# A graph layer's group of 18 edge columns: six instead of five fetched by matmuls, the transposes split among the fetches

## The chip, the cores and the metric

The kernel runs on one core of one Trainium2 chip. The time is device microseconds of one execution; several executions give a median. Lower is better. A profiled execution also has a span, from its first to its last instruction.

## What is computed

Four graph layers run one after another on 3125 nodes of 64 features and 103125 edges that are sorted by their target node; each ends with a layer norm over the old features plus the layer's result. The change concerns the first, a graph attention layer with two heads. Cut to what matters:

```python
h_edge = ((atom[src] + bond) @ W).reshape(-1, H, D)
h_node = (atom @ W).reshape(-1, H, D)
el = einsum('ehd,hd->eh', h_edge, attn_l)
er = einsum('nhd,hd->nh', h_node, attn_r)
s = leaky_relu(el + er[dst], 0.2)
ex = exp(s - segment_max(s, dst)[dst])
alpha = ex / segment_sum(ex, dst)[dst]
h = segment_sum(h_edge * alpha[..., None], dst).mean(axis=1)
```

The kernel never forms `h_edge`: it weighs and sums `atom[src] + bond` and projects the sums of the nodes.

## The kernel before

The edges lie in 128 partitions of 810 columns each, so that every partition holds 810 consecutive edges. The columns are worked through in 45 groups of G = 18 columns. For each group the features of the 18 x 128 source nodes come into one of U = 5 slots of `ring` in two ways.

**By GpSimd.** `gather_group` (line 517) issues one indirect DMA a column (line 521) for the first GP = 18 - C columns of the group; in the first layer C was 5, so 13 columns. A slot's indices (and the group's bond features) are loaded by SyncE (`load_indices`, line 371) as soon as the weighted sum of the group five before has begun (`slot_free`).

**By TensorE.** The last C columns are fetched by matmuls. A node's number is split into a quotient and a rest modulo 5: 125 partitions of the features, split into three bf16 terms, hold 25 nodes each (five tiles `a` of five nodes). VectorE makes one-hot tiles from the quotients (`hot_tile`, line 1047, the instruction at line 1050), three groups in flight, from rows that SyncE broadcasts (`load_srow`, line 385). `fetch(g, q)` (line 756) then issues 15 matmuls a column (5 tiles x 3 terms, line 768), into one PSUM bank a column; q = 0 takes three columns and q = 1 two (`PARTS`, line 52). VectorE picks one of the five candidates of each edge with one copy (line 1074) and four predicated copies (line 1075) a part; the predicate `mask` is copied by ScalarE.

**The attention.** When the 18 columns of a group are there, VectorE adds the bond features (`add_bond`, line 1099, the instruction at line 1107). TensorE transposes the 18 columns two at a time in nine fp32 transposes (`turn`, line 774, line 784) into three PSUM banks (7, 5 and 6, `turn_ps`, line 251); ScalarE copies them out in three copies (`copy_turned`, line 626, line 630); TensorE multiplies them by the attention vectors (`dots`, 9 products that the profile shows as 18, line 796). VectorE makes the logits (lines 1127 to 1139), ScalarE the exponentials and the weighted rows (`weigh_rows`, line 605; line 620, 18 multiplications a head), and VectorE sums them along the partition (`sum_weighed`, line 1176, line 1191, 36 instructions a group). Between these sums the same loop puts the next one-hot tiles and picks (`fetch_steps`, line 1142). SyncE stores the summed rows.

**The order of the work** is written out by hand on each engine. TensorE fetches groups 0 and 1, transposes group 0 and takes its products; then for every g:

```python
fetch(g + 2, 0)
turn(g + 1)
fetch(g + 2, 1)
dots(g + 1)
```

VectorE runs `logits(g + 1)`, `add_bond(g + 2)`, `sum_weighed(g)`, where the sum of g begins only when the first part of the fetch of g + 3 is there; its one-hot tiles are those of g + 4, its picks those of g + 3. ScalarE runs `weigh_rows(g)`: the exponentials of g, head 0's 18 multiplications, then the three copies of g + 1's transposes, then head 1's 18 multiplications. GpSimd issues the gathers of group after group. In the first layer it also fetches the edge starts between group 0 and group 1 and scatters node terms between group 1 and group 2.

Of the kernel before, what the change touches and what calls it, by code (L numbers as in the profile page):

```python
# [22 lines left out]
BF16 = mybir.dt.bfloat16  # L23
# [6 lines left out]
D = 64  # L30
P = 128
J = 810
EP = P * J
NP = 125
NK = N // NP
G = 18
U = 5
# [8 lines left out]
CH = [65, 64, 64, 65]  # L46
CHUNKS = [(0, 6), (6, 13), (13, 19), (19, 25)]
STORES = 16 * len(CHUNKS)
C = [5, 7, 7, 7]
CM = max(C)  # L50
GP = [G - c for c in C]
PARTS = [[(0, (c + 1) // 2), ((c + 1) // 2, c)] for c in C]
NT = 5
# [28 lines left out]
def gnn(nc, x, src, src_t, dst, attr3, attr64, w0, attn_l, attn_r, gamma, beta,  # L82
        w1, mu, inv_sigma, bias1, w3, att_src, att_dst, bias3, out):
    with ExitStack() as ctx:
# [20 lines left out]
        ring = ring_big[:, 0:U * G * D].rearrange("p (s j f) -> p s j f", s=U, j=G)  # L105
# [3 lines left out]
        wz = sb("wz", [P, 4, 65 * (G + 1)])  # L109

        pseudo = wz[:, :, :].rearrange("p a c -> p (a c)")[:, 0:3 * J].rearrange("p (j d) -> p j d", d=3)
        before_loops = ring_big[:, U * G * D:]
# [4 lines left out]
        spare_big = sb("spare_big", [P, 4, 65 * (G + 1)])  # L117
# [7 lines left out]

        def hot_shape(l):

            return (C[l], P + 2) if l == 0 else (1, C[l] * P)

        def hot_column(l, g, a, c):  # L130

            return hot(l, g)[:, a, c, 0:P] if l == 0 else hot(l, g)[:, a, 0, c * P:(c + 1) * P]

        def hot(l, g):

            rows, pitch = hot_shape(l)
            n = NT * rows * pitch // 2
            i = g % HR
            space, o = wz[:, :, :].rearrange("p a c -> p (a c)"), i * n
            if l and i == 2:  # L140
                space, o = before_loops if l == 1 else spare_big[:, :, :].rearrange("p a c -> p (a c)"), 0
            return space[0:NP, o:o + n].bitcast(BF16).rearrange("p (a c e) -> p a c e", a=NT, c=rows)

        ends = rows_big[0:NP, 0:NK * 256]
        er_mx = sb("er_mx", [P, 2 * J + 2 * (J + 1)])
# [41 lines left out]
        ident = sb("ident", [P, P])  # L187
# [6 lines left out]
        xt = sb("xt", [NP, NK, D])  # L194
# [50 lines left out]
        ps = ctx.enter_context(nc.psum_tensor("ps", [P, 8, 512], F32))  # L245
# [4 lines left out]

        def turn_ps(b):

            return ps[:, (7, 5, 6)[b], 0:6 * D]

        dots_ps = ps[:, 7, 6 * D:6 * D + 2 * G]

# [34 lines left out]
        bond_added, turned, turn_copied, dots_ready = (sem(n) for n in (  # L291
            "bond_added", "turned", "turn_copied", "dots_ready"))
# [11 lines left out]
        fetched = [[sem(f"fetched{l}_{q}") for q in range(2)] for l in range(4)]  # L304
# [31 lines left out]
        for l in range(4):  # L336
            BATCH0.append(BATCHES[-1][-1][1] if BATCHES else 0)
            BATCHES.append([])
            n = BATCH0[-1]
# [380 lines left out]
        def _(pe):  # L720
# [7 lines left out]
            for a in range(2):  # L728
                last = nc.tensor.transpose(pb[0][:, (2 + a) * D:(3 + a) * D], w1a[:, a * 128:(a + 1) * 128],
                                           ident[0:D, 0:D])  # L730
            for k in range(4):
                last = nc.tensor.transpose(pb[0][0:D, (4 + k) * D:(5 + k) * D], w1a[:, k * D:(k + 1) * D], ident[0:D, 0:D])
# [6 lines left out]
            for v in range(4, 6):  # L739
                last = nc.tensor.matmul(pb[1][:, v * D:(v + 1) * D], attb[0:D, v, :], w3t[:, :], start=True, stop=True)  # L740
            last = nc.tensor.matmul(pb[1][:, 6 * D:6 * D + 2], w0t[:, :, :].rearrange("p a f -> p (a f)"),
                                    attb[:, 0:2, 0], start=True, stop=True)
# [3 lines left out]
            for b in range(NK):  # L746
                last = nc.tensor.matmul(pt[1][0:NP, b:b + 1], sel[:, b::NK], ones[:, 0:1], start=True, stop=True)
# [3 lines left out]
            for l in range(4):  # L751
# [1 line left out]
                stride = ROWW[l] // units  # L753
                pe.wait_ge(split_ready[l], 1)

                def fetch(g, q):

                    if g >= NG:
                        return
                    if q == 0:  # L760
                        pe.wait_ge(hot_ready[l], g + 1)
                    if g:
                        pe.wait_ge(filled[l], fills(g - 1, q))
                    c0, c1 = PARTS[l][q]
                    for c in range(c0, c1):
                        for a in range(NT):
                            for t in range(3):
                                last = nc.tensor.matmul(  # L768
                                    ps[:, BANK0[l][q] + c - c0, 0:NB * D], hot_column(l, g, a, c),
                                    split(l)[:, t, a * NB:(a + 1) * NB, :].rearrange("p b f -> p (b f)"),  # L770
                                    start=(a == 0 and t == 0), stop=(a == NT - 1 and t == 2))
                    last.then_inc(fetched[l][q], 1)

                def turn(g):

                    if g >= NG:
                        return
                    pe.wait_ge(bond_added, g + 1)
                    if g:
                        pe.wait_ge(turn_copied, g * 3)  # L780
                    for b in range(3):
                        for c in range(3):
                            j = 6 * b + 2 * c
                            last = nc.tensor.transpose(turn_ps(b)[:, c * P:(c + 1) * P],
                                                       ring[:, g % U, j:j + 2, :].rearrange("p j f -> p (j f)"),
                                                       ident[:, :])
                        last.then_inc(turned, 1)

                def dots(g):

# [9 lines left out]
                if l == 0:  # L800
                    for g in range(2):
                        fetch(g, 0)
                        fetch(g, 1)
                    turn(0)
                    dots(0)
                    for g in range(NG):
                        fetch(g + 2, 0)
                        turn(g + 1)
                        fetch(g + 2, 1)
                        dots(g + 1)  # L810
                else:
                    for g in range(NG):
                        fetch(g, 0)
                        fetch(g, 1)
# [5 lines left out]
                for k in range(units):  # L820
                    tail = row_slot(l, NG - 1)[:, G - 1, k * stride:k * stride + ch]
                    last = nc.tensor.transpose(pb[0][0:ch, k * P:(k + 1) * P], tail, ident[:, :])
# [3 lines left out]
                if l == 1:  # L826
                    for k in range(4):
                        last = nc.tensor.matmul(pb[1][:, 0:D], carry_t[0:D, k, 0:P], w1t[:, k, :],
                                                start=(k == 0), stop=(k == 3))
                else:  # L830
                    for k in range(units):
                        last = nc.tensor.transpose(pb[1][:, k * stride:k * stride + ch], carry_t[0:ch, k, 0:P],
                                                   ident[0:ch, 0:ch])
                        if l in SOFT:
                            last = nc.tensor.transpose(pb[1][:, k * stride + 65:k * stride + 66], mc[0:1, k, 0:P],
                                                       ident[0:1, 0:1])
                last.then_inc(carry_back, 1)
                pe.wait_ge(carry_ready, l + 1)
                for b0, b1 in bank_blocks(l):
                    if rounds >= 4:  # L840
                        pe.wait_ge(corr_copied, rounds - 3)
                    for b in range(b0, b1):
                        last = nc.tensor.matmul(pa[rounds % 4][0:NP, (b - b0) * w:(b - b0 + 1) * w],
                                                sel[:, b::NK], carry[:, 0:w], start=True, stop=True)
# [56 lines left out]
        def _(dve):  # L901
            v = nc.vector
# [144 lines left out]
            def hot_tile(l, g, a):  # L1047

                rows = hot_shape(l)[0]
                return v.tensor_scalar(hot(l, g)[:, a, :, 0:C[l] * P // rows],  # L1050
                                       srow16(l, g).rearrange("n (c e) -> n c e", c=rows),
                                       nid5[:, a:a + 1], None, ALU.is_equal)

# [523 lines left out]
```

## Time and profile before

| | us |
|---|---|
| median of 3 runs | 3410.73 (3409.43 to 3413.14) |
| the profiled execution | 3393.39 |
| its span | 3391.6 |
| first layer's groups in it, from the first matmul fetch to the last bond addition | 123.56 to 878.66 |

Engines: PE is TensorE's matmuls, PEld its weight loads, DVE VectorE, ACT ScalarE, POOL GpSimd, SPq the queue of SyncE. "125x320 bf16 x45" is 45 matmuls; a busy time of several lines joined together counts overlaps once. "<-issue" is idle time in which the engine waited for nothing that the profile shows. A span of a matmul reaches beyond the start of the next one, since they are pipelined, so the pace is read from start to start.

### The profile page before, as it was taken

The page shows a single profiled execution, that of the slowest core. Times are in us where ns is not written, and L with a number is a line of the kernel's source. Part 1 is how long each engine was busy: PE and PEld are TensorE (multiplying, and loading weights), DVE is VectorE, ACT ScalarE, POOL GpSimd, SP SyncE. Part 2 cuts the span into 40 slices and gives each one's busy share as a digit, 9 for nine tenths or more (in the row PEclk, how much of TensorE's full clock was granted, in tenths as well). Part 3 has the DMA queues.
Part 4 walks back from the last instruction along what each step waited for, and adds up shares of the span by engine and source line. Part 5 has one row for each costly group of instructions (what it writes and reads, how often), then busy time and mean ns, then how long its engine had stood idle before and what let it go on. Part 6 is the DMA issues. An engine that isn't in the chain of part 4 may idle for free.

```text
span 3391.6 us, 58388 instructions
## 1 busy us (share of the span) xinstructions
PE 2781.9 (82%) x19376; PEld 2018.1 (60%) x19376; DVE 2514.4 (74%) x8030; ACT 1363.4 (40%) x5553; POOL 2276.6 (67%) x2256
## 2 busy tenths in 40 slices
PE   2499888888539888888855999999982899999983
PEld 1377666666436666666635666666662566666763
DVE  6589888888666888877884466666675588888886
ACT  1267666666407787777771000000000133233332
POOL 6777777777437666666624777777756777777743
PEclk9999888999659999999985999999995999999995
DMA  8145444444213555555543233333331233333321
GB/s 218 38 129 166 143 141 138 147 136 141 92 41 90 183 190 175 182 173 172 181 175 89 57 79 79 84 84 76 82 90 29 61 80 87 85 78 86 86 66 41
DMA packets 169190, 379.02 MB, mean 112 GB/s; under 512 B 77699, under 2 KB 102515, under 8 KB 157238
## 3 DMA queue, kind: packets, MB, share of 16 engines
q1 hardware_dynamic: 87782, 290.46, 23.2%
q0 software_dynamic: 81104, 84.82, 14.1%
q8 instruction: 152, 2.49, 0.3%
q14 instruction: 152, 1.25, 0.1%
HBM read 155.32 MB, written 219.59 MB: 111 GB/s over the span
## 4 chain that ended last, share of the span: by engine, by line
PE 27%; DVE 17%; issue 7%; POOL 3%; DMA 1%; DVEq 0%; ACT 0%; SPq 0%; POOLq 0%
PE ps L768 27%; DVE ring_big L1075 4%; DVE rows_big L1191 3%; DVE rows_big L1216 2%; POOL rows_big L555 2%; DVE rows_big L1284 2%; DVE wz L1050 1%; DVE spare_big L1284 1%; POOL er_edges L532 1%; DVE spare_big L1050 1%; DVE ring_big L1074 0%; DMA xw<-quot_tab 0%; DMA rows_big<-run_tab,end_i 0%; PE ps L883 0%; DMA run_tab<-spare_big 0%
## 5 line engine op out<-in xcount | busy, mean ns | idle before, releaser
L521 POOL DMA_INDIRECT ring_big<-x_tab,idx x1485 | 1451.2, 977 | 652.2 <-issue 423.5
L768 PE MATMUL ps<-gauss,wz 125*128 125x320 bf16 x6300 | 871.9, 301 | 104.6 <-DVE wz L1050 103.6
L768 PEld LDWEIGHTS ps<-gauss,wz 125*128 125x128 bf16 x6300 | 613.9, 98 | 361.6 <-issue 81.8
L521 POOL DMA_INDIRECT ring_big<-in_x,idx x585 | 593.3, 1014 | 180.6 <-issue 178.0
L768 PE MATMUL ps<-spare_big,wz 125*128 125x320 bf16 x3375 | 516.1, 316 | 100.7 <-DVE wz L1050 100.7
L1075 DVE COPY_PREDICATED ring_big<-mask,ps 128x192 f32<-128x192 uint8 (+2 forms) x1440 | 548.1, 381 | 11.4 <-DVE rows_big L1191 0.6
L1191 DVE SCALAR_TENSOR_TENSOR rows_big<-rows_big,wexp 128x65 f32<-128x65 f32 x1860 | 467.0, 278 | 85.8 <-issue 74.1
L768 PE MATMUL ps<-er_mx,wz 125*128 125x320 bf16 x3150 | 444.8, 304 | 84.9 <-DVE wz L1050 84.9
L768 PEld LDWEIGHTS ps<-spare_big,wz 125*128 125x128 bf16 x3375 | 346.7, 104 | 251.7 <-issue 81.4
L620 ACT ACTIVATE rows_big<-ring_big,wexp 128x64 f32<-128x64 f32 x1890 | 462.3, 335 | 0.0
L768 PE MATMUL ps<-gauss,spare_big 125*128 125x320 bf16 x3150 | 436.8, 301 | 25.0 <-DVE ring_big L1075 16.0
L640 ACT ACTIVATE rows_big<-ring_big,gauss 128x64 f32<-128x64 f32 x1620 | 390.0, 333 | 130.7 <-DMA run_tab<-rows_big 100.5
L768 PEld LDWEIGHTS ps<-er_mx,wz 125*128 125x128 bf16 x3150 | 310.6, 99 | 218.8 <-DVE wz L1050 61.0
L768 PEld LDWEIGHTS ps<-gauss,spare_big 125*128 125x128 bf16 x3150 | 307.2, 98 | 154.1 <-DVE spare_big L1050 17.1
L1216 DVE SCALAR_TENSOR_TENSOR rows_big<-rows_big,neg,ring_big 128x64 f32<-128x64 f32 x810 | 224.0, 276 | 225.8 <-PE ps L768 220.1
L1050 DVE TENSOR_SCALAR wz<-xw,nid 125x896 bf16<-125x896 int16 (+1 forms) x675 | 344.8, 518 | 36.3 <-DMA xw<-quot_tab 36.3
L609 ACT ACTIVATE wexp<-wexp_in 128x72 f32<-128x72 f32 (+1 forms) x90 | 22.4, 248 | 723.5 <-DVE wexp_in L1139 723.5
L596 ACT COPY mask<-place 128x35 uint8<-128x35 uint8 (+1 forms) x180 | 36.9, 211 | 631.8 <-DVE ring_big L1075 590.2
L1284 DVE SCALAR_TENSOR_TENSOR rows_big<-rows_big,keep 128x256 f32<-128x256 f32 x525 | 250.5, 477 | 44.9 <-DVEq L1275 36.3
L555 POOL DMA_INDIRECT rows_big<-run_tab,end_i x100 | 128.0, 1280 | 205.9 <-DMA run_tab<-spare_big 100.1
L768 PE MATMUL ps<-er_mx,ring_big 125*128 125x320 bf16 x1575 | 223.9, 305 | 36.0 <-DVE ring_big L1050 25.4
L640 ACT ACTIVATE spare_big<-ring_big,gauss 128x64 f32<-128x64 f32 x810 | 195.0, 334 | 60.0 <-DMA run_tab<-spare_big 48.2
(261 smaller groups left out, 2293.9 us busy)
## 6 DMA issues: line engine op xcount, KB each, us to landing
run_tab<-rows_big SPq DMA_DIRECT2D x30, 2304.0 KB, 7.6
run_tab<-rows_big SPq DMA_DIRECT2D x30, 1188.0 KB, 4.4
run_tab<-spare_big SPq DMA_DIRECT2D x15, 2304.0 KB, 7.6
xw<-quot_tab SPq DMA_DIRECT2D x135, 218.8 KB
run_tab<-rows_big SPq DMA_DIRECT2D x45, 594.0 KB, 3.1
rows_big<-in_edge_attr SPq DMA_DIRECT2D x45, 576.0 KB, 4.2
run_tab<-rows_big SPq DMA_DIRECT2D x45, 576.0 KB, 5.8
ring_big<-x_tab,idx POOLq DMA_INDIRECT x1485
```

What stands on the lines that cost most here:

```text
L521: nc.gpsimd.indirect_dma_start(ring[:, s, j, 0:D], None, x_tab[l], bass.IndirectOffsetOnAxis(ap=idx[:, s, j:j + 1], axis=0)).then_inc(gath ...
L532: nc.gpsimd.indirect_dma_start(er_edges, bass.IndirectOffsetOnAxis(ap=put_i[:, k:k + 1], axis=0), er_n[:, k, :], None).then_inc(er_put, 16)
L555: nc.gpsimd.indirect_dma_start(ends[:, k * ROWW[l]:(k + 1) * ROWW[l]], None, run_tab[l], bass.IndirectOffsetOnAxis(ap=end_i[:, k:k + 1], a ...
L596: nc.scalar.copy(mask[:, g % U, :, 0:C[l]], place[:, :, g, CM - C[l]:CM]).then_inc(mask_ready[l], 1)
L620: ins = nc.scalar.activation(rows[:, j, h * 66:h * 66 + D], ring[:, s, j, :], ACT.Copy, scale=wexp[:, s, 0, h, j:j + 1])
L640: ins = nc.scalar.activation(rows[:, j, k * D:(k + 1) * D], ring[:, s, j, :], ACT.Copy, scale=gauss[:, k, g * G + j:g * G + j + 1])
L768: last = nc.tensor.matmul(ps[:, BANK0[l][q] + c - c0, 0:NB * D], hot_column(l, g, a, c), split(l)[:, t, a * NB:(a + 1) * NB, :].rearrange( ...
L1050: return v.tensor_scalar(hot(l, g)[:, a, :, 0:C[l] * P // rows], srow16(l, g).rearrange("n (c e) -> n c e", c=rows), nid5[:, a:a + 1], Non ...
L1075: return v.copy_predicated(to, mask[:, s, b, c0:c1].rearrange("p (c a) -> p c a", a=1) .broadcast_to([P, n, D]), of)
L1191: ins = v.scalar_tensor_tensor(rows[:, j, c0:c1], back[:, G - 1, c0:c1] if j == 0 else rows[:, j - 1, c0:c1], wexp[:, s, 1, h, j:j + 1], r ...
L1216: ins = v.scalar_tensor_tensor(rows[:, j, :], back[:, G - 1, :] if j == 0 else rows[:, j - 1, :], neg[:, g * G + j:g * G + j + 1], ring[:, ...
L1284: ins = v.scalar_tensor_tensor(rows[:, j, :], back[:, G - 1, :] if j == 0 else rows[:, j - 1, :], keep[:, g * G + j:g * G + j + 1], rows[: ...
```

## The change

In the first layer TensorE fetches six columns (three and three) and GpSimd gathers twelve. The sixth column takes PSUM bank 5, so the second and the third part of the transposes share bank 6: the third waits until ScalarE has copied the first two of its own group. The transposes are issued in three parts, two behind the fetch's first part and one between the second part's first two columns and its last. The one-hot tiles of the first layer are laid out as three rows of 256 columns (pitch 258) instead of five rows of 128 (pitch 130), each of the five tiles by itself; three of the fifteen move to `xt`. Nothing changes in the other three layers.

```diff
-C = [5, 7, 7, 7]
+C = [6, 7, 7, 7]
...
-            return (C[l], P + 2) if l == 0 else (1, C[l] * P)
+            return (C[l] // 2, 2 * P + 2) if l == 0 else (1, C[l] * P)
...
+            if l == 0 and i == 2 and a >= 2:
+                space, o = xt[:, :, :].rearrange("p k f -> p (k f)"), (a - 2) * n
...
-            return ps[:, (7, 5, 6)[b], 0:6 * D]
+            return ps[:, (7, 6, 6)[b], 0:6 * D]
...
-                def fetch(g, q):
+                def fetch(g, q, columns=None):
...
-                    if q == 0:
+                    c0, c1 = PARTS[l][q]
+                    first, end = columns or (c0, c1)
+                    if q == 0 and first == c0:
                         pe.wait_ge(hot_ready[l], g + 1)
-                    if g:
+                    if g and first == c0:
                         pe.wait_ge(filled[l], fills(g - 1, q))
-                    c0, c1 = PARTS[l][q]
-                    for c in range(c0, c1):
+                    for c in range(first, end):
...
-                    last.then_inc(fetched[l][q], 1)
+                    if end == c1:
+                        last.then_inc(fetched[l][q], 1)

-                def turn(g):
+                def turn(g, b):
...
                     pe.wait_ge(bond_added, g + 1)
-                    if g:
-                        pe.wait_ge(turn_copied, g * 3)
-                    for b in range(3):
-                        for c in range(3):
...
+                    if g or b == 2:
+                        pe.wait_ge(turn_copied, g * 3 + b // 2 * 2)
+                    for c in range(3):
...
+                    last.then_inc(turned, 1)
...
-                    turn(0)
+                    for b in range(3):
+                        turn(0, b)
                     dots(0)
                     for g in range(NG):
                         fetch(g + 2, 0)
-                        turn(g + 1)
-                        fetch(g + 2, 1)
+                        turn(g + 1, 0)
+                        turn(g + 1, 1)
+                        fetch(g + 2, 1, (3, 5))
+                        turn(g + 1, 2)
+                        fetch(g + 2, 1, (5, 6))
                         dots(g + 1)
```

`hot` now returns one tile `a` of a group at a time, and `hot_tile` and `hot_column` call it so.

## Rows read from the trace of the kernel before

**Rows 1.** Busy us of each engine by stretches; then granted clock, DMA share, GB/s.
```profile
300.00:400.00 100.00, 87.27 (x618) 65.64 (x617) 86.22 (x358) 63.41 (x259) 76.84 (x77) 0.93 0.48 148
...
500.00:600.00 100.00, 85.98 (x593) 64.64 (x591) 82.12 (x334) 63.37 (x257) 76.87 (x76) 0.90 0.47 140
```

**Rows 2.** GpSimd's gathers (line 521), 141 to 880 us: min/median/max ns, first and last.
```profile
L521 POOL DMA_INDIRECT ring_big<-in_x,idx x559: 940/945/2127, 141.1 to 874.3; - x187
```

**Rows 3.** Who waited for whom, 141 to 880 us: total, times, longest (us).
```profile
POOL ring_big L521 <- issue: 170.4, 559, 0.3
...
DVE ring_big L1107 <- DMA ring_big<-in_x,idx: 75.4, 26, 4.4
PE ps L784 <- DVE ring_big L1107: 72.2, 29, 7.2
```

**Rows 4.** Timeline (start, us, what): first fetch, slot 0 set free, last addition.
```profile
123.56 21.85 PE L768 MATMUL ps<-spare_big,wz 125*128 125x320 bf16 x150 [81.36 <-DVE wz L1050]
...
180.64 0.36 SPq L374 DMA_DIRECT2D idx<-in_src  x1
...
878.66 1.36 DVE L1107 TENSOR_TENSOR ring_big<-ring_big,rows_big 128x1152 f32<-128x1152 f32 x1 [3.54 <-DMA ring_big<-in_x,idx]
```

**Rows 5.** Timeline of TensorE, a group and a half without a wait.
```profile
172.17 2.07 PE L796 MATMUL ps<-pair_vec,ring_big 128*128 128x4 f32 x18
174.10 6.27 PE L768 MATMUL ps<-spare_big,wz 125*128 125x320 bf16 x45
180.21 1.15 PE L784 MATMUL ps<-ident,ring_big 128*128 128x128 f32 x9
181.19 4.24 PE L768 MATMUL ps<-spare_big,wz 125*128 125x320 bf16 x30
185.27 2.07 PE L796 MATMUL ps<-pair_vec,ring_big 128*128 128x4 f32 x18
```

**Rows 6.** Timeline of VectorE from one bond addition to the next.
```profile
255.65 1.35 DVE L1107 TENSOR_TENSOR ring_big<-ring_big,rows_big 128x1152 f32<-128x1152 f32 x1
256.93 0.48 DVE L1191 SCALAR_TENSOR_TENSOR spare_big<-rows_big,wexp,spare_big 128x65 f32<-128x65 f32 x2
...
264.09 0.53 DVE L1050 TENSOR_SCALAR wz<-xw,nid 125x640 bf16<-125x640 int16 x1
...
270.02 1.35 DVE L1107 TENSOR_TENSOR ring_big<-ring_big,rows_big 128x1152 f32<-128x1152 f32 x1
```

**Rows 7.** Timeline of GpSimd beside the addition of 255.65 us.
```profile
256.18 1.64 POOL L521 DMA_INDIRECT ring_big<-in_x,idx  x1 [0.30 <-issue]
258.12 0.94 POOL L521 DMA_INDIRECT ring_big<-in_x,idx  x1 [0.30 <-issue]
```

**Rows 8.** Timeline of ScalarE in the same group.
```profile
255.76 0.26 ACT L609 ACTIVATE wexp<-wexp_in 128x72 f32<-128x72 f32 x1 [5.36 <-DVE wexp_in L1139]
...
260.69 1.20 ACT L630 COPY ring_big<-ps 128x384 f32<-128x384 f32 x3
```

**Rows 9.** Forms of VectorE's copies and one-hot tiles: count, busy us, mean ns; last, next layer's.
```profile
L1050 DVE TENSOR_SCALAR wz<-xw,nid 125x640 bf16<-125x640 int16 x205 | 110.1, 537 | 0.0
L1075 DVE COPY_PREDICATED ring_big<-mask,ps 128x192 f32<-128x192 uint8 x176 | 63.8, 363 | 0.8
...
L1075 DVE COPY_PREDICATED ring_big<-mask,ps 128x128 f32<-128x128 uint8 x176 | 50.8, 289 | 0.9
...
L1050 DVE TENSOR_SCALAR wz<-xw,nid x150: 434/445/635, 1000.9 to 1717.2; 125x896 bf16<-125x896 int16 x150
```

**Rows 10.** Timeline of TensorE around waits of 0.36 and 0.46 us.
```profile
231.91 2.07 PE L796 MATMUL ps<-pair_vec,ring_big 128*128 128x4 f32 x18
234.34 7.96 PE L768 MATMUL ps<-spare_big,wz 125*128 125x320 bf16 x45 [0.36 <-DVE wz L1050]
...
257.05 1.21 PE L784 MATMUL ps<-ident,ring_big 128*128 128x128 f32 x9 [0.46 <-DVE ring_big L1107]
258.10 4.24 PE L768 MATMUL ps<-spare_big,wz 125*128 125x320 bf16 x30
```

More of the change, by code:

```diff
@@ L126, in hot_shape, with hot @@
         def hot_shape(l):
-            return (C[l], P + 2) if l == 0 else (1, C[l] * P)
+            return (C[l] // 2, 2 * P + 2) if l == 0 else (1, C[l] * P)
         def hot_column(l, g, a, c):
-            return hot(l, g)[:, a, c, 0:P] if l == 0 else hot(l, g)[:, a, 0, c * P:(c + 1) * P]
-        def hot(l, g):
+            rows = hot_shape(l)[0]
+            per = C[l] // rows
+            return hot(l, g, a)[:, c // per, c % per * P:(c % per + 1) * P]
+        def hot(l, g, a):
             rows, pitch = hot_shape(l)
-            n = NT * rows * pitch // 2
+            n = rows * pitch // 2
             i = g % HR
-            space, o = wz[:, :, :].rearrange("p a c -> p (a c)"), i * n
+            space, o = wz[:, :, :].rearrange("p a c -> p (a c)"), (i * NT + a) * n
+            if l == 0 and i == 2 and a >= 2:
+                space, o = xt[:, :, :].rearrange("p k f -> p (k f)"), (a - 2) * n
             if l and i == 2:
-                space, o = before_loops if l == 1 else spare_big[:, :, :].rearrange("p a c -> p (a c)"), 0
-            return space[0:NP, o:o + n].bitcast(BF16).rearrange("p (a c e) -> p a c e", a=NT, c=rows)
+                space, o = before_loops if l == 1 else spare_big[:, :, :].rearrange("p a c -> p (a c)"), a * n
+            return space[0:NP, o:o + n].bitcast(BF16).rearrange("p (c e) -> p c e", c=rows)
         ends = rows_big[0:NP, 0:NK * 256]
@@ L778, in turn @@
                     pe.wait_ge(bond_added, g + 1)
-                    if g:
-                        pe.wait_ge(turn_copied, g * 3)
-                    for b in range(3):
-                        for c in range(3):
[L783 to L787, printed above, removed]
+                    if g or b == 2:
+                        pe.wait_ge(turn_copied, g * 3 + b // 2 * 2)
+                    for c in range(3):
+                        j = 6 * b + 2 * c
+                        last = nc.tensor.transpose(turn_ps(b)[:, c * P:(c + 1) * P],
+                                                   ring[:, g % U, j:j + 2, :].rearrange("p j f -> p (j f)"),
+                                                   ident[:, :])
+                    last.then_inc(turned, 1)
                 def dots(g):
@@ L1049, in hot_tile @@
                 rows = hot_shape(l)[0]
-                return v.tensor_scalar(hot(l, g)[:, a, :, 0:C[l] * P // rows],
+                return v.tensor_scalar(hot(l, g, a)[:, :, 0:C[l] * P // rows],
                                        srow16(l, g).rearrange("n (c e) -> n c e", c=rows),
```

## The prediction

> **What bounds the kernel now.** I read the busy table by stretches first [rows 1]. Between 200 and 880 us the first layer runs its 45 groups. From 300 us on TensorE is busy 86 to 87 of 100 us, VectorE 82 to 86; GpSimd shows 77, which looks the freest. The list of gathers and the waits correct that [rows 2, 3]: 559 gathers start between 141.1 and 874.3 us, and in that whole stretch GpSimd's only idle time is 0.30 us of issue before each (170.4 us in 559 pieces). It never waits for anyone. Its queue is full from end to end, at (874.3 - 141.1) / 558 = 1.314 us a gather, or 13 x 1.314 = **17.08 us a group**. The others wait for it: VectorE's bond addition (line 1107) stood 75.4 us for gathers, and TensorE's transposes (line 784) 72.2 us for that addition [rows 3]. The last bond addition, of group 44, starts at 878.66 us after 3.54 us of waiting for its gathers [rows 4]; what follows in the layer is the same work before and after, so I count how much earlier that addition starts.
>
> How much room the other engines have is seen where they don't wait. TensorE from 174.10 us: 45 matmuls until 180.21 (6.11 us), nine transposes until 181.19 (0.98), 30 matmuls until 185.27 (4.08), 18 dot products for 2.07 [rows 5]: 13.24 us a group at 2.4 GHz, 0.136 us a matmul. VectorE from one bond addition to the next with no wait: 255.65 to 270.02, **14.37 us** [rows 6]. So GpSimd is 2.7 us a group behind the next engine and decides, once the five slots of the ring no longer hold gathers made ahead.
>
> **The change, part by part.**
>
> *One gather fewer (12 instead of 13).* Its price is between the plain pitch, 0.945 + 0.30 = 1.25 us [rows 2, 3], and the mean, 1.314. The difference is mostly one long gather a group: the one that starts at 256.18, beside the bond addition of 255.65, takes 1.64 us, the next 0.94 [rows 6, 7]. That one stays, since the addition stays, so I take 1.25: GpSimd needs 15.83 us a group. Group 0's gather lies ahead of other waits and gives nothing; group 1's lets the queue start 1.25 us earlier, at 139.8.
>
> The Trainium skill, SBUF — State Buffer, "Who interferes with whom", has VectorE's `tensor_scalar` able to take a port pair from GpSimd for its whole length; by that the larger one-hot tiles would lengthen gathers by up to 5 x 0.107 us a group, 16.4 in place of 15.8. The gathers beside the five tiles that end at 264.62 take 0.94 like the others [rows 2, 6, 7], so the sum goes by the row.
>
> *15 matmuls more.* 15 x 0.136 = 2.04 us. TensorE needs 13.24 + 2.04 = **15.28 us** at 2.4 GHz. That is no longer beside other work: GpSimd needs 15.83 in the long run, but TensorE also starts later (below).
>
> *The transposes in three parts.* They cost 0.98 us together wherever they stand. The third part now shares a bank with the second and waits for two of ScalarE's copies; behind that wait stand the sixth column's 15 matmuls, the dot products and the next fetch, and behind ScalarE's third copy, which now waits for the third transpose, 18 multiplications and VectorE's weighted sum of the next period. Working from one sum to the next: ScalarE starts at 255.76, right after the logits, and its copies begin at 260.69, so the second copy is done some 5.8 us after the logits (three take 1.20) [rows 8]. With VectorE at 14.74 and TensorE at 15.28, VectorE waits 0.54 us before each sum, so the logits end 0.54 + 1.36 (the addition) = 1.9 us before the fetch's first part ends; the copies are done 3.9 us after it, and TensorE comes to the third part 0.65 + 4.08 = 4.7 us after it. No wait, with 0.8 us to spare. The third copy then ends about 5.8 us after the fetch's first part and the 18 multiplications (4.4 us) at 10.2; they are wanted at 15.3. Nothing.
>
> *VectorE.* Five copies of the second part go from two columns to three: 5 x (0.363 - 0.289) = 0.37 us [rows 9]. The five one-hot tiles grow from 640 to 768 columns in three rows instead of five. No row has that shape: 896 columns in one row took 0.445 us in the next layer, 640 in five rows 0.537; by columns alone 768 would be 0.644. I keep 0.537, between them and from the same loop (range -0.46 to +0.54 us a group). VectorE needs 14.74 us (14.3 to 15.3), under TensorE: nothing, while TensorE covers it.
>
> *Queues.* SyncE issues the same transfers in the same order; each one-hot index row is a fifth larger and lands as early as before. ScalarE's mask copy has 30 columns for 25: nothing, ScalarE being busy 63 of 100 us [rows 1].
>
> *The start.* The first two groups are fetched before the loop: 30 matmuls more, 30 x 0.136 = 4.1 us behind the 150 of 123.56 us [rows 4], on the path, since the first addition comes after them. The third part of group 0's transposes waits for two copies of 0.48 us with no matmuls in between: 1.0 us. Group 2's sixth column: 2.0 us. So the first weighted sum, which frees slot 0 (SyncE asks for the next indices then, at 180.64 before [rows 4]), comes at 180.4 + 7.1 = 187.5 us. GpSimd, through with group 4 at 139.8 + 3 x 15.83 = 187.3, waits some 2 us for those indices.
>
> *The sum.* By TensorE: from 187.5, 41 more first parts of a fetch at 15.28 are 626.5 us; then 7.3 us until group 44's last column is there (0.66 + 4.08 + 0.33 + 2.04, and 0.2 to be seen) and 5.8 until its addition (264.62 to 270.02, and 0.37) [rows 6]: 827.1 us. By GpSimd: 189.7 + 40 x 15.83 = 822.9 for the end of its queue, the last gather starting 1.3 before, and the addition 878.66 - 874.3 = 4.4 after that: 826.0. The two are one microsecond apart; TensorE is later. 878.66 - 827.1 = 51.6 us gained. I allow one fetch at the lower clock (below, 1.67 us): **50 us**. The profiled execution took 3393.39 us with a span of 3391.6, so it would take 3343; it lies 17.3 us under the median of the runs, 3410.73, against which I set the forecast: **3361 us**.
>
> **The rivals.**
>
> *The clock eats it (slower).* From 300 us on the granted clock is 0.90 to 0.93 [rows 1], 1.2 GHz for a fifth of the time at 0.90. Row by row: after the dot products of 231.91 and a wait of 0.36 us the 45 matmuls took 7.96 us, 1.67 more than the 6.29 at full speed [rows 10]. If each group paid that, TensorE would need 16.95 us and the addition come at 187.5 + 41 x 16.95 + 13.1 = 895.6: 17 us slower, 3428. The change loses from 16.54 us a group, three such stretches in four groups. Against it: the waits that went before were for one-hot tiles. Those are ready 264.62 - 256.93 = 7.7 us after the sum starts [rows 6]; TensorE now comes for them at 9.2, so the dots run straight into the fetch, as at 172.17, where the 45 that followed took 6.27 [rows 5]. Transposes with a wait of 0.46 before them at 257.05 left the next 30 matmuls at 4.24 [rows 10]. The Trainium skill, TensorE: Matmul & The Clock Gate, "Part 4: PE-mode transpose", says that transposes do not count as busy for the clock; by that, scattering them between the fetch pieces speaks for this rival, and the trace bears it out only where idle time stands beside the dots. Chance 0.08.
>
> *GpSimd still sets the end.* If TensorE loses no time at the start, 826.0 or a little under: 53 us gained, 3358. For it: 15.83 is the larger period. Against: the late start. Chance 0.12.
>
> *The hand-over over the shared bank.* If the one-hot tiles cost 0.644, VectorE needs 15.28, the logits come 0.54 later and the 0.8 us to spare shrink to 0.26; with some jitter TensorE stands at the third part. Each 0.1 us of that is 41 x 0.1 = 4.1 us. At 0.4 us, 15.68 a group: 35 us gained, 3376. At 1 us 11 are left. For it: three engines within half a microsecond of each other. Chance 0.17.
>
> *The gather is not what GpSimd's time goes to.* If its time were spent by group, 12 gathers would take 17 us as 13 do, and with the late start nothing would change: 3411. Against: each gather has its own 0.945 and 0.30. Chance 0.03.
>
> **How the numbers follow.** Forecast 0.60. The range is 3352 (all of 44 x 1.314 = 58 us) to 3386 (the hand-over at about 0.6 us); the clock and the last rival are left out. A measurement here can tell about 0.2%, 7 us. Faster by more: 0.60 + 0.12 + 0.16; slower by more: 0.07; between: 0.05, from the hand-over's end, the last rival and a mild clock.
>
> **What would show it.** Right: GpSimd's idle time before gathers is no longer issue alone, bond additions come every 15.2 to 15.6 us, VectorE waits for TensorE's fetch and hardly for gathers, the granted clock in the layer is 0.97 or more, transposes' third part starts without idle time. Wrong: a clock near 0.90, idle time before line 784 put down to ScalarE's copies, gathers of more than 1.314 us pitch, or one-hot tiles over 0.65 us.

## The result and the profile after

| | before | after |
|---|---|---|
| median, us | 3410.08 (4 runs, 3407.87 to 3413.14) | 3361.59 (4 runs, 3356.93 to 3364.76) |
| ratio, 95% interval | | 0.9856 [0.9839, 0.9873] |
| profiled execution's span | 3391.6 | 3363.0 |
| last bond addition starts, us in the span | 878.66 | 833.15 |

The forecast was 3361 us; the median came out 48.5 us lower than before. Run beside four other kernels later, the changed kernel had 3354.55 us against 3406.49, a ratio of 0.9856 [0.9838, 0.9874] once more. The last bond addition moved by 45.5 us. What follows it is the same code, and it took 3391.6 - 878.7 = 2512.9 us in the one profiled execution and 3363.0 - 833.2 = 2529.8 in the other, and 2516.6 in a second one of the changed kernel. That scatter is why two spans tell less than the start of that addition, and I use the addition below, beside the ratios.

The table by stretches, the same columns as [rows 1]:

```profile
300.00:400.00 100.00, 99.23 (x765) 76.54 (x763) 96.73 (x384) 68.90 (x281) 76.32 (x77) 1.00 0.49 150
500.00:600.00 100.00, 99.61 (x764) 76.36 (x762) 97.16 (x386) 69.31 (x282) 76.37 (x78) 1.00 0.50 152
```

TensorE shows busy for the whole stretch, at a granted clock of 1.00 where it had 0.93 and 0.90. VectorE is just behind, with 97. GpSimd shows the same 76 as before and no longer decides, as its gathers and the waits from 139 to 850 us say (they answer to [rows 2, 3]; the transposes are line 789, the bond addition line 1116, the gathers line 525):

```profile
L525 POOL DMA_INDIRECT ring_big<-in_x,idx x516: 940/945/2071, 139.4 to 811.1; - x172
```

```profile
POOL ring_big L525 <- issue: 155.7, 511, 0.3
...
PE ps L789 <- DVE ring_big L1116: 16.5, 18, 7.6
...
DVE rows_big L1200 <- issue: 11.4, 20, 3.4
...
POOL ring_big L525 <- DMA idx<-in_src: 6.5, 5, 3.5
```

No bond addition waits for a gather any more (75.4 us before): that line is gone from the list. In five places GpSimd waits for a slot's indices (6.5 us in all). TensorE's transposes wait 16.5 us for additions, 7.6 of it once at the start (72.2 before), and the sums' first instruction, which the profile books as issue, waits 11.4 us for fetches. Its last gather starts 22 us before the last addition; before it was 4.4.

One and a half groups of TensorE, answering to [rows 5], and VectorE's additions and the first instruction of the sums that follow (lines 1116 and 1200), answering to [rows 6]:

```profile
413.29 6.27 PE L773 MATMUL ps<-spare_big,wz 125*128 125x320 bf16 x45
419.48 0.87 PE L789 MATMUL ps<-ident,ring_big 128*128 128x128 f32 x6
420.19 4.24 PE L773 MATMUL ps<-spare_big,wz 125*128 125x320 bf16 x30
424.26 0.49 PE L789 MATMUL ps<-ident,ring_big 128*128 128x128 f32 x3
424.59 2.20 PE L773 MATMUL ps<-spare_big,wz 125*128 125x320 bf16 x15
426.63 2.07 PE L801 MATMUL ps<-pair_vec,ring_big 128*128 128x4 f32 x18
428.56 6.27 PE L773 MATMUL ps<-spare_big,wz 125*128 125x320 bf16 x45
435.00 0.88 PE L789 MATMUL ps<-ident,ring_big 128*128 128x128 f32 x6 [0.17 <-DVE ring_big L1116]
```

```profile
418.08 1.34 DVE L1116 TENSOR_TENSOR ring_big<-ring_big,rows_big 128x1152 f32<-128x1152 f32 x1
419.90 0.48 DVE L1200 SCALAR_TENSOR_TENSOR rows_big<-spare_big,wexp,rows_big 128x65 f32<-128x65 f32 x2 [0.48 <-issue]
...
433.59 1.35 DVE L1116 TENSOR_TENSOR ring_big<-ring_big,rows_big 128x1152 f32<-128x1152 f32 x1
...
448.87 1.35 DVE L1116 TENSOR_TENSOR ring_big<-ring_big,rows_big 128x1152 f32<-128x1152 f32 x1
...
833.15 1.35 DVE L1116 TENSOR_TENSOR ring_big<-ring_big,rows_big 128x1152 f32<-128x1152 f32 x1
```

From one fetch to the next TensorE takes 428.56 - 413.29 = 15.27 us, and the profile shows no wait in them. The additions come at 15.51 and 15.28 us in turn, 15.4 on average. In the second of these groups the profile has 0.17 us of waiting for VectorE's addition before the transposes at 435.00. But the first is no different: its addition ends at 418.08 + 1.34 = 419.42 and its transposes start at 419.48, as the second's do at 435.00 after an end at 434.94. In both, the addition releases the transposes, and 15.27 us is not yet TensorE's own time; e4 shows that time below.

### The profile page after: what moved, and what is told of

It reads as the page before. It is cut to its first block, busy times and chain, and to the rows that moved or that the text cites. A ratio compares the mean times of both kernels' runs of the same rounds, so it can differ in the third digit from the quotient of the medians.

```text
span 3363.0 us, 59782 instructions
## 1 busy us (share of the span) xinstructions
PE 2832.5 (84%) x20051; PEld 2059.7 (61%) x20051; DVE 2547.5 (76%) x8030; ACT 1362.3 (41%) x5553; POOL 2216.6 (66%) x2211
## 4 chain that ended last, share of the span: by engine, by line
PE 26%; DVE 18%; issue 7%; POOL 3%; DMA 1%; DVEq 0%; ACT 0%; SPq 0%; POOLq 0%
PE ps L773 26%; DVE ring_big L1084 4%; DVE rows_big L1200 3%; DVE rows_big L1225 3%; POOL rows_big L559 2%; DVE rows_big L1293 2%; DVE wz L1059 2%; DVE spare_big L1293 1%; POOL er_edges L536 1%; DVE spare_big L1059 1%; DVE ring_big L1083 1%; DMA xw<-quot_tab 0%; DMA rows_big<-run_tab,end_i 0%; PE ps L892 0%; DMA run_tab<-spare_big 0%
## 5 line engine op out<-in xcount | busy, mean ns | idle before, releaser
L525 POOL DMA_INDIRECT ring_big<-in_x,idx x540 | 538.0, 996 | 171.7 <-issue 162.7
L1084 DVE COPY_PREDICATED ring_big<-mask,ps 128x192 f32<-128x192 uint8 (+1 forms) x1440 | 564.5, 392 | 11.5 <-DVE rows_big L1200 0.6
L773 PE MATMUL ps<-spare_big,wz 125*128 125x320 bf16 x3240 | 473.0, 301 | 79.4 <-DVE wz L1059 79.4
L773 PE MATMUL ps<-er_mx,wz 125*128 125x320 bf16 x3150 | 452.1, 307 | 85.6 <-DVE wz L1059 85.6
L773 PE MATMUL ps<-gauss,spare_big 125*128 125x320 bf16 x3150 | 438.1, 301 | 24.8 <-DVE ring_big L1084 14.6
L773 PEld LDWEIGHTS ps<-spare_big,wz 125*128 125x128 bf16 x3240 | 318.7, 99 | 196.8 <-issue 79.5
L773 PEld LDWEIGHTS ps<-er_mx,ring_big 125*128 125x128 bf16 x1575 | 157.4, 101 | 105.7 <-DVE ring_big L1059 29.6
```

What stands on the lines that cost most here:

```text
L525: nc.gpsimd.indirect_dma_start(ring[:, s, j, 0:D], None, x_tab[l], bass.IndirectOffsetOnAxis(ap=idx[:, s, j:j + 1], axis=0)).then_inc(gath ...
L773: last = nc.tensor.matmul(ps[:, BANK0[l][q] + c - c0, 0:NB * D], hot_column(l, g, a, c), split(l)[:, t, a * NB:(a + 1) * NB, :].rearrange( ...
L1084: return v.copy_predicated(to, mask[:, s, b, c0:c1].rearrange("p (c a) -> p c a", a=1) .broadcast_to([P, n, D]), of)
```

## The experiments

Eight runs follow, four beside each other and four more later, each set with the kernel before on the same chip (median 3403.67 us over 23 runs, then 3406.49 over 9). "Last addition" is the start of group 44's bond addition in the profiled execution.

| run | ratio to before, 95% | last addition, us |
|---|---|---|
| e1, split alone | 0.9988 [0.9975, 1.0] | 888.19 |
| e2, a gather put back | 0.9977 [0.9963, 0.9991] | 875.04 |
| e3, two bf16 terms | 0.9871 [0.9844, 0.9897] | 832.70 |
| e4, flat one-hot tiles | 0.989 [0.9869, 0.9912] | 847.71 |
| e0, changed kernel again | 0.9856 [0.9838, 0.9874] | 834.37 |
| e5, transposes together | 1.0322 [1.03, 1.0344] | 994.18 |
| e6, addition in thirds | 0.9844 [0.9825, 0.9863] | 828.78 |
| e7, thirds and two terms | 0.9782 [0.9762, 0.9802] | 805.07 |

**Is it the gather or the order?** e1 leaves five columns to TensorE and changes only the order of the transposes, with the bank that two parts then share and the waits inside `turn` that go with it (not shown). Its third part stands behind the whole second part of the fetch:

```diff
-            return ps[:, (7, 5, 6)[b], 0:6 * D]
+            return ps[:, (7, 6, 6)[b], 0:6 * D]
...
-                        turn(g + 1)
-                        fetch(g + 2, 1)
+                        turn(g + 1, 0)
+                        turn(g + 1, 1)
+                        fetch(g + 2, 1)
+                        turn(g + 1, 2)
```

> Five columns by matmul as before, only the transposes split over two banks (two parts before the second part of the fetch, the third behind it). Theory (the gain is the removed gather: GpSimd sets the pace before, TensorE after): GpSimd still issues 13 gathers, 17.1 us a group, and the time stays at 3410 us within 0.2%, granted clock in the layer about 0.90. Rival A (the split order itself, by keeping TensorE's clock up, made the gain): at least 20 us faster, clock over 0.95. Rival B (the third part's wait for ScalarE's copies costs TensorE time that counts): at least 10 us slower.

Its additions wait for gathers as before, and TensorE's clock stays low (columns as in the first table; then the waits from 200 to 800 us, and the last addition):

```profile
500.00:600.00 100.00, 86.57 (x600) 64.00 (x598) 84.69 (x351) 64.56 (x262) 76.83 (x77) 0.91 0.47 145
```

```profile
DVE ring_big L1109 <- DMA ring_big<-in_x,idx: 69.3, 22, 5.2
```

```profile
888.19 1.36 DVE L1109 TENSOR_TENSOR ring_big<-ring_big,rows_big 128x1152 f32<-128x1152 f32 x1 [3.74 <-DMA ring_big<-in_x,idx]
```

The order alone gains nothing (0.9988), and does no harm while GpSimd paces. That e1's last addition lies 9.5 us behind the 878.66 of before says little: the profiled execution was the slowest of its ten (3410.05 us, their median 3400.60). e2 keeps all of the change and puts a thirteenth gather back, into a tile that nobody reads:

```diff
+                if l == 0:
+                    nc.gpsimd.indirect_dma_start(
+                        scrap[:, s, :], None, x_tab[l],
+                        bass.IndirectOffsetOnAxis(ap=idx[:, s, GP[l]:GP[l] + 1], axis=0)).then_inc(gathered[s], 16)
```

> The changed kernel with a thirteenth gather per group put back on GpSimd's queue, into a scrap tile that nobody reads; TensorE still fetches six columns. Theory: GpSimd paces again at 17.1 us a group, last bond addition near 878 us, time 3405 to 3415 us, VectorE waits for gathers, and the granted clock in the layer falls back to about 0.90 because TensorE waits. Rival A (order and clock made the gain): 3360 to 3370 us, clock stays at 1.00.

The gain goes but for 0.2%: the last addition is back at 875.04 us, 42 of the 45.5 us. The clock expected was too low, though: it is 1.00 until 400 us, while the ring still holds gathers made ahead, and 0.93 to 0.98 after that, since TensorE, with six columns to fetch, waits less than with five.

```profile
300.00:400.00 100.00, 99.41 (x765) 76.53 (x763) 96.74 (x385) 68.22 (x279) 76.54 (x78) 1.00 0.49 149
500.00:600.00 100.00, 91.33 (x665) 69.41 (x663) 84.74 (x330) 62.53 (x254) 76.23 (x79) 0.93 0.47 145
```

So the gather is what the change gains, and the clock follows from who waits: in e2 it is higher than before the change, and the gain is gone all the same.

**Who paces the changed kernel?** e3 takes a third of TensorE's fetch away, by leaving out the third bf16 term in the first layer:

```diff
+                terms = 3 if l else 2
...
-                            for t in range(3):
+                            for t in range(terms):
```

> The changed kernel without the third of the three bf16 terms in the first layer's fetch (60 matmuls a group instead of 90; the fetched features are less exact). Theory (TensorE paces the changed kernel): TensorE needs 15.28 - 4.08 = 11.2 us a group, the next bounds are GpSimd at 15.6 to 15.8 and VectorE at 15.0; the last bond addition comes at about 816 us in place of 833, so 15 to 20 us faster than the changed kernel: 3342 to 3348 us. Rival C (VectorE or GpSimd already sets the changed kernel's pace): within 4 us of 3362.

A miss: the last addition comes at 832.70 us, no earlier than the changed kernel's 833.15, and the median, 3361.19 us, is the number that rival C named. But the way there is not rival C's. At first e3's additions come every 14.96 us, against 15.4 in the changed kernel:

```profile
247.96 1.35 DVE L1117 TENSOR_TENSOR ring_big<-ring_big,rows_big 128x1152 f32<-128x1152 f32 x1
262.92 1.35 DVE L1117 TENSOR_TENSOR ring_big<-ring_big,rows_big 128x1152 f32<-128x1152 f32 x1
```

Meanwhile GpSimd's lead, from the start of a group's last gather to the group's addition, shrinks from 16 us (group 3) to 2.5 (group 15); in the changed kernel it is never under 22. With the lead used up, the additions wait for gathers again (total, times and longest, 200 to 800 us), and the gathers run to 828.4 us instead of 811.1:

```profile
DVE ring_big L1117 <- DMA ring_big<-in_x,idx: 22.4, 16, 3.6
```

```profile
L525 POOL DMA_INDIRECT ring_big<-in_x,idx x516: 940/947/2122, 140.4 to 828.4; - x172
```

That is (828.4 - 140.4) / 515 = 1.336 us a gather, 16.0 us a group; the changed kernel has 1.304, or 15.65. TensorE's fetch does set the changed kernel's pace, together with VectorE's addition (below), but GpSimd stands right behind and becomes slower as soon as it paces. Two long gathers and the additions beside them, in e3, show where the 0.4 us a group come from:

```profile
515.44 1.68 POOL L525 DMA_INDIRECT ring_big<-in_x,idx  x1 [0.30 <-issue]
...
530.24 1.84 POOL L525 DMA_INDIRECT ring_big<-in_x,idx  x1 [0.30 <-issue]
```

```profile
514.94 1.36 DVE L1117 TENSOR_TENSOR ring_big<-ring_big,rows_big 128x1152 f32<-128x1152 f32 x1 [3.26 <-DMA ring_big<-in_x,idx]
...
529.91 1.35 DVE L1117 TENSOR_TENSOR ring_big<-ring_big,rows_big 128x1152 f32<-128x1152 f32 x1
```

The gather of 530.24 ends at 532.08, 0.82 us after the addition that was running when it began; so does the one of 515.44 (517.12, 0.82 after 516.30). Each waits out the addition and then takes nearly its plain time. The rest of the traces agree: in e3 48 gathers begin during an addition, and 44 of them end 0.81 to 0.83 us after it (the other four began in its first 0.04 us and took their plain 0.94); in the changed kernel's trace all 43 end 0.81 or 0.82 us after it. I read the growth so: an addition that itself waited for gathers starts at a fixed distance behind the last of them and catches the same gather of a later group again and again. In e3 17 of the 48 do begin 0.32 to 0.35 us into the addition, but why was not tested by itself. The Trainium skill, SBUF — State Buffer, "Who interferes with whom", says that a VectorE instruction with two SBUF inputs contends with a GpSimd instruction that reads SBUF; here that is 0.7 to 0.9 us for one gather.

e7 tests that by cutting the addition into three instructions, with e3's two terms kept; e6 does the same with all three terms:

```diff
+                for b in range(3):
+                    at = ring[:, s, b * third:(b + 1) * third, :]
+                    v.tensor_tensor(at, at, added[:, b * third:(b + 1) * third, :], ALU.add).then_inc(bond_added, 1)
...
-                    pe.wait_ge(bond_added, g + 1)
+                    pe.wait_ge(bond_added, 3 * g + b + 1)
```

> The run with two of the three bf16 terms (first layer's fetch without the third), and the bond addition in three instructions. There GpSimd paced at 1.336 us a gather, its long gathers (up to 2 us) beside the bond additions. Theory (a gather that meets an addition waits for the rest of that instruction): with additions of 0.5 us the long gathers shrink to under 1.5 us, the pitch to 1.28 to 1.30, last addition at 812 to 820 us against 832.7 there. Rival I (the long gathers have another cause, or wait for all three): pitch stays at 1.33, last addition at 830 to 835.

The last addition comes at 805.07 us, 27.6 earlier than e3's and earlier than I expected, and the kernel takes 3326.0 us, ratio 0.9782. The gathers that begin during an addition take at most 1.36 us (2.12 in e3). A pitch of (801.8 - 139.4) / 515 = 1.286 us is what was expected:

```profile
L525 POOL DMA_INDIRECT ring_big<-in_x,idx x516: 940/947/2000, 139.4 to 801.8; - x172
```

```profile
500.00:600.00 100.00, 80.08 (x573) 58.21 (x571) 99.03 (x406) 68.73 (x284) 76.23 (x79) 0.97 0.53 163
```

Here VectorE paces, busy for 99 of 100 us, and TensorE, at 80, has room. Whether fewer long gathers or the earlier release of the transposes gave more of the 27.6 us isn't taken apart. e7 is the fastest of all, at the price of a less exact fetch.

> The changed kernel with the bond addition in three instructions of six columns, each releasing its own part of the transposes. Theory (0.1 us a group of the 15.39 is TensorE and VectorE holding each other up, the rest TensorE's own 15.28): TensorE waits for no bond addition any more, 15.25 to 15.30 us a group, last addition at 827 to 830 us, 3 to 6 us faster than the changed kernel. Rival H (VectorE is the bound and three instructions cost it 0.1 to 0.2 us more): 15.5 us a group, 4 to 8 us slower.

With all three terms the last addition comes at 828.78 us, 4.4 and 5.6 earlier than in the changed kernel's two traces, as expected, and from 200 to 800 us no transposes wait for an addition. But TensorE meets the next hand-over: its third part of the transposes comes 391.52 - 387.28 = 4.24 us after the 30 matmuls begin, where the changed kernel has 4.07 (420.19 to 424.26). It starts 0.14 us after the end of ScalarE's second copy (391.38), just as in e5 below, where the profile shows the wait:

```profile
386.62 0.82 PE L789 MATMUL ps<-ident,ring_big 128*128 128x128 f32 x6
387.28 4.24 PE L773 MATMUL ps<-spare_big,wz 125*128 125x320 bf16 x30
391.52 0.52 PE L789 MATMUL ps<-ident,ring_big 128*128 128x128 f32 x3
```

```profile
390.55 0.83 ACT L634 COPY ring_big<-ps 128x384 f32<-128x384 f32 x2
```

In the ratio, 0.9844 [0.9825, 0.9863] against 0.9856 [0.9838, 0.9874], a few microseconds can't be told apart. So taking the hand-over between TensorE and VectorE away brings some 0.1 us a group here, and it shows in the trace only.

**What does the split buy?** e5 issues the three parts of the transposes together:

```diff
                         turn(g + 1, 1)
-                        fetch(g + 2, 1, (3, 5))
                         turn(g + 1, 2)
-                        fetch(g + 2, 1, (5, 6))
+                        fetch(g + 2, 1)
```

> The changed kernel with its three parts of transposes issued together, ahead of the second part of the fetch; the third still waits for two of ScalarE's copies, now with no matmuls before it. Theory (the split hides the hand-over of the shared bank): TensorE stands 1.5 to 2 us a group before the third part (the copies come about 4 us after the fetch's first part, less as VectorE waits longer), 17 us a group, last bond addition at 890 to 905 us, 55 to 75 us slower than the changed kernel. Rival F (ScalarE's copies are there in time anyway, the split buys nothing): within 5 us of it. Rival G (the wait beside the transposes also costs TensorE's clock): clock under 0.95 in the layer and over 18 us a group.

More than expected, and nearest to rival G (over 18 us a group, clock 0.93 to 0.95): 994.18 us, 161 later than the changed kernel, 3.2% slower than before the change. TensorE stands for ScalarE's copies, and the matmuls behind that start at half speed (timeline of e5: 516.87 to 518.30 for six is 0.24 us each, against 0.137 from 520.58 to 521.40):

```profile
512.85 0.82 PE L789 MATMUL ps<-ident,ring_big 128*128 128x128 f32 x6
516.51 0.52 PE L789 MATMUL ps<-ident,ring_big 128*128 128x128 f32 x3 [2.84 <-ACT ring_big L634]
516.87 1.64 PE L773 MATMUL ps<-spare_big,wz 125*128 125x320 bf16 x6
518.30 2.44 PE L773 MATMUL ps<-spare_big,xt 125*128 125x320 bf16 x9
520.58 0.98 PE L773 MATMUL ps<-spare_big,wz 125*128 125x320 bf16 x6
521.40 1.39 PE L773 MATMUL ps<-spare_big,xt 125*128 125x320 bf16 x9
```

I had let the copies come earlier as VectorE waits longer. They did not: VectorE's picks of the fetch's second part now stand too (81.1 us from 200 to 800 us, which the profile books as issue; TensorE's fetch is what they need), so the logits came late with the rest.

```profile
PE ps L789 <- ACT ring_big L634: 89.3, 31, 3.3
DVE ring_big L1082 <- issue: 81.1, 31, 3.6
```

In this order of work the sixth column is thus worth having only with the split.

**The shape of the one-hot tiles.** e4 makes them one row, as in the other layers:

```diff
-            return (C[l] // 2, 2 * P + 2) if l == 0 else (1, C[l] * P)
+            return 1, C[l] * P
```

> The changed kernel with its one-hot tiles as one row of 768 columns, as in the other layers, instead of three rows of 256. Theory (VectorE's tiles at 0.605 us bring it to 15.0 us a group, so close to TensorE's 15.28 that the two hold each other up by 0.1 us): a flat tile costs 0.40 to 0.45 us, VectorE 14.2, TensorE waits for no bond addition any more, 15.28 us a group: 3 to 6 us faster than the changed kernel, 3356 to 3359. Rival D (flat tiles take GpSimd's port for their whole length): gathers beside the tiles grow by 0.4 us each, GpSimd needs over 17 us a group, 40 us or more slower than the changed kernel. Rival E (the hand-over comes from the wait for the last matmul alone, not from VectorE's length): within 1 us of the changed kernel.

First the theory, then a weaker rival D. VectorE's tiles fall from 0.605 to 0.413 us (forms of VectorE: count, busy us, mean ns; the changed kernel, then e4), and from 200 to 480 us TensorE waits for no addition and goes by its own time (the first rows below, e4's timeline): 424.70 - 409.56 = 15.14 us a group. But the gathers grow, median and all, GpSimd's lead is gone by group 22, and from there it paces. Over the whole layer it needs (845.2 - 140.6) / 515 = 1.368 us a gather, 16.4 us a group.

```profile
409.56 6.27 PE L773 MATMUL ps<-spare_big,wz 125*128 125x320 bf16 x45
415.67 0.82 PE L789 MATMUL ps<-ident,ring_big 128*128 128x128 f32 x6
416.33 4.24 PE L773 MATMUL ps<-spare_big,wz 125*128 125x320 bf16 x30
...
424.70 6.27 PE L773 MATMUL ps<-spare_big,wz 125*128 125x320 bf16 x45
```

```profile
L1059 DVE TENSOR_SCALAR wz<-xw,nid 125x768 bf16<-125x768 int16 x168 | 101.3, 605 | 0.0
```

```profile
L1059 DVE TENSOR_SCALAR wz<-xw,nid 125x768 bf16<-125x768 int16 x161 | 66.1, 413 | 0.0
```

```profile
L525 POOL DMA_INDIRECT ring_big<-in_x,idx x516: 940/998/2326, 140.6 to 845.2; - x172
```

The last addition is 14.6 us later than in the changed kernel. Part of the 1.368 is the long gather beside additions, as in e3 (1.336); the rest I put down to the tiles. Leaving aside the gathers beside additions, one that overlaps a one-hot tile took 1.055 us on average in e4 and one that overlaps none 0.964; in the changed kernel it is 0.962 and 0.961. A tile in rows costs VectorE 0.19 us more and leaves GpSimd alone.

> The changed kernel itself once more, beside the next three on the same chip: last bond addition at 833 us within 2 us in its trace, TensorE 15.4 us a group; the time within 0.3% of 0.986 of the kernel before.

As expected: 834.37 us and a ratio of 0.9856.

## Why the prediction was right

Point by point, with what the trace gives:

- **GpSimd paced before.** Right: e2 puts the gather back and the gain goes, e1 shows that the order gains nothing by itself.
- **15.83 us a group for twelve gathers.** 15.65 in the changed kernel, with 6.5 us of waiting for indices in all of it. When GpSimd paces (e3) it is 16.0, because then the long gather grows; I had taken that one as constant. GpSimd's last gather starts at 811.1, not 821.6 (the 822.9 of the sum less 1.3), so the two ways of the sum were further apart than the 1 us I wrote.
- **15.28 us of TensorE.** Too long by 0.14: alone it takes 15.14 (e4). I had put the dot products in with their busy span, 2.07 us, though the next fetch starts 1.93 us after them (172.17 to 174.10 in [rows 5]). And it does not pace the layer alone: the changed kernel needs 15.40.
- **No wait at the third part.** Right, with less to spare: ScalarE's second copy ends at 423.94 and TensorE comes to the third part at 424.26, 0.3 us rather than 0.8 (timeline of ScalarE in the changed kernel):

```profile
423.12 0.82 ACT L634 COPY ring_big<-ps 128x384 f32<-128x384 f32 x2
424.79 0.48 ACT L634 COPY ring_big<-ps 128x384 f32<-128x384 f32 x1 [0.85 <-PE ps L789]
```

- **VectorE at 14.74 us, "nothing, while TensorE covers it".** This is the step that was mis-sized: together with the delays at its hand-overs to TensorE, VectorE costs 0.26 us a group (15.40 less 15.14). The tile took 0.605 us, not 0.537: I had put its columns and its rows on one scale with the flat tile. The two shapes in rows alone, 0.537 for 640 columns and 0.605 for 768, differ by 0.53 ns a column and the two flat ones, 0.413 for 768 (e4) and 0.445 for 896, by 0.25, so I should not have interpolated between them. VectorE without waits is at 14.96 (e3, before its gathers run out), which TensorE's 15.14 would still cover.
- **The loop that paces.** What I left out is the delay at each hand-over. TensorE's first part of a fetch, begun at 413.29, is through 6.11 us later (e4), at 419.40; the sum that waits for it starts at 419.90; sum, logits and addition end at 434.94; the transposes start at 435.00. That is 15.60 us. From the transposes of 419.48 TensorE needs until 428.56 + 6.11 = 434.67 to be through with the next first part: 15.19 us. The two stretches make a loop over two groups, since the sum waits for the one and the transposes for the other: 15.60 + 15.19 = 30.79 us, 15.40 a group, which is what the additions show. Neither engine is that slow; the loop is. e4, with a shorter sum, opens it, and e6, with an earlier release, opens it too but then waits 0.17 us for ScalarE's copies, so that 0.1 of the 0.26 us is left and 4.4 to 5.6 us in all.
- **The start.** The indices of slot 0 are asked for at 188.72 us; 180.64 + 7.1 = 187.7 was expected.
- **The sum.** 833.15 against 827.1: 1.0 us from the start, the rest 41 times 0.12 us. That 15.28 came so near to 15.40 is luck: the 0.14 us too much for the dot products made up for half of the 0.26 that the loop costs. The allowance of 1.67 us for the clock wasn't needed. So 45.5 us were gained there where I forecast 50; the 48.5 us of the medians lie between, and the scatter of what follows is larger than that difference. That the median came within 1 us of the forecast is luck too; what the runs bear out is the gather, at a price of about 1 us for each of 44 groups.
- **The rivals.** The clock: 1.00 instead of 0.90, as the dots run straight into the fetch. GpSimd setting the end: no, but e3 shows that it was next. The hand-over over the shared bank did not wait; e6 shows it next in line (0.17 us) and e5 what it costs where nothing hides it. The hand-over that did cost is another one, over the bond addition. The gather not being the price: e2 refutes it.

The Trainium skill, SBUF — State Buffer, "Who interferes with whom", says that a `tensor_scalar` can enter a mode that keeps GpSimd off the ports that they share. For the tiles in rows the trace still says no (median gather 945 ns in the changed kernel), for the flat ones of e4 it says yes (998 ns). In the kernel before, the gathers beside the five tiles that end at 264.62 did not all take 0.94 us, as the prediction has it: two took 1.01 and 1.02. On average a tile made no difference there either.

## What to carry to other kernels

An engine that shows 77% busy can be the bound: look for one whose only idle time is its own issue, and price the work taken off it by its pitch. An engine that shows 99% busy need not be the bound by itself: measure its pace from start to start, and compare it with a run in which its neighbour is faster. Before moving work to the next engine, add up every other engine's group as exactly, with the delay from one engine's end to the other's start, since three of them stood within half a microsecond of each other here and each further step changed who paces. A queue with a lead can be slower per group than the rest and still not show, until the lead is used up. A hand-over through a shared buffer is free only while other work stands between its two sides: the same three transposes cost nothing in one order and 161 us over the layer in another.

## What was not expected of the hardware

An indirect gather that begins more than 0.04 us into a VectorE addition of two SBUF operands ends no sooner than 0.81 us after that instruction: 1.84 us in place of 0.945 beside an addition of 1.35. Three additions in place of one, together with two bf16 terms, gave 27.6 us over two terms alone.

The one-hot instruction ran 768 columns in 0.413 us as one row and in 0.605 as three rows of pitch 258, and only the faster form lengthened the gathers (median 998 ns against 945).
